# Experts written out for TensorE, and zeros multiplied in its waits

### What is the reference?

```python
x = x + tanh(g_xattn[0]) * attention(layernorm(x), ctx, mask, Wq, bq, Wk, bk, Wv, bv)
xt = layernorm(x).reshape(T, D)
scores = softmax(einsum('td,ed->te', xt, Wr))
k_scores, k_ids = top_k(scores, 2)
k_w = k_scores / (k_scores.sum(-1, keepdims=True) + eps)
combine = sum(one_hot(k_ids, E) * k_w[..., None], axis=1)
h = relu(einsum('td,efd->etf', xt, Wg)) * einsum('td,efd->etf', xt, Wu)
out = einsum('te,etd->td', combine, einsum('etf,edf->etd', h, Wd))
x = x + tanh(g_ffn[0]) * out
```

### What was edited?

TensorE's loop over pairs of experts becomes a Python loop, so that the program holds experts 1 to 7 one behind the other; the loop over blocks in each stays. The 36 zeros now stand ahead of the ranks in each of the four batch steps, 26 stand behind them, and 7 stand behind the second and the third group of transposes of each step. Another 54 stand behind the last list; they write to another PSUM bank, and wait until ScalarE has read the router's scores from it.

```diff
-WARM = 36
+WARM_PICK = 36
+WARM_EXPS = 26
+WARM_TURN = 7
+WARM_LAST = 54
...
+        warm_last = ps[:, 0, 0:256]
...
-            def keep_warm(n, listing=False):
+            def keep_warm(n, listing=False, o=warm_ps):
 
                 for _ in range(n):
                     if listing:
                         pe.matmul(ids_ps, warm_in[:, 0:P], warm_in[:], start=False, stop=False)
                     else:
-                        pe.matmul(warm_ps, warm_in[:, 0:P], warm_in[:], start=True, stop=True)
+                        pe.matmul(o, warm_in[:, 0:P], warm_in[:], start=True, stop=True)
...
             for a in range(NB):
                 for i in range(PAIRS):
                     turn_exps(a, i)
+                    if i in (1, 2):
+                        keep_warm(WARM_TURN, listing=a > 1)
...
                     list_tokens(a - 1)
+                keep_warm(WARM_PICK, listing=a > 0)
                 rank_tokens(a)
-                if a + 1 < NB:
-                    keep_warm(WARM, listing=a > 0)
+                keep_warm(WARM_EXPS, listing=a > 0)
             pe.wait_ge(ranks_read, NB)
             pe.matmul(ranks[:, 0:E], ones[:], picked_before[:], start=True, stop=True).then_inc(counted, 1)
             list_tokens(NB - 1)
+            pe.wait_ge(router_read, NG * NB)
+            keep_warm(WARM_LAST, o=warm_last)
...
             expert(0, 0, first=True)
-            with pe.Fori(0, E // 2 - 1) as pair:
-                expert(pair * 2 + 1, 1)
-                expert(pair * 2 + 2, 0)
-            end, both = expert(E - 1, 1)
+            for e in range(1, E):
+                end, both = expert(e, e % 2)
```

### What does the profiler show before the change?

How to read it: one execution, slowest core, us unless ns; L and a number is a source line. 1 busy time by engine, 2 the same in 40 slices (tenths; PEclk the granted TensorE clock), 3 DMA queues, 4 the chain that set the end, 5 groups by cost and what they waited for, 6 DMA issues and landing times.

```text
span 838.3 us, 15820 instructions
## 1 busy us (share of the span) xinstructions
PE 772.3 (92%) x5881; PEld 734.7 (88%) x5882; DVE 423.2 (50%) x1027; ACT 309.3 (37%) x591; POOL 236.6 (28%) x330
## 2 busy tenths in 40 slices
PE   8997997559999999999989999999997999999991
PEld 6675775339999999999979999999997999999991
DVE  4357797746543364455336443345433554543431
ACT  2505375415332343344324323234322443433330
POOL 1010110021433334333324332334332343333422
PEclk9678697559999999999999999999999999999996
DMA  8820206220522115222412511112521142221111
GB/s 318 298 101 1 102 27 228 102 79 14 189 32 31 27 27 189 32 33 65 138 26 38 182 28 29 25 27 38 181 32 27 25 143 71 32 32 27 29 25 24
DMA packets 27956, 64.42 MB, mean 77 GB/s; under 512 B 3408, under 2 KB 21456, under 8 KB 25360
## 3 DMA queue, kind: packets, MB, share of 16 engines
q1 hardware_dynamic: 13280, 44.02, 13.9%
q0 software_dynamic: 13920, 19.45, 13.9%
q10 hardware_dynamic: 720, 0.46, 0.2%
HBM read 45.69 MB, written 18.22 MB: 76 GB/s over the span
## 4 chain that ended last, share of the span: by engine, by line
PE 84%; DVE 5%; ACT 3%; issue 3%; DMA 1%; POOL 0%; DVEq 0%; POOLq 0%; ACTq 0%
PE ps L1083 24%; PE ps L1084 24%; PE ps L1085 24%; PE ps L1180 5%; PE ps L1253 2%; DMA out_padded<-y_sb,meta 1%; PE ps L1091 1%; PE ps L1158 1%; DVE stats L722 1%; ACT col_step L609 1%; ACT sc L578 1%; PE ps L1170 1%; PE ps L1133 1%; PE ps L1093 1%; PE ps L1160 1%
## 5 line engine op out<-in xcount | busy, mean ns | idle before, releaser
L1083 PE MATMUL ps<-xt_hi,w_hi 128*128 128x256 f32 x1152 | 329.1, 286 | 10.9 <-issue 8.6
L1084 PE MATMUL ps<-xt_lo,w_hi 128*128 128x256 f32 x1152 | 328.2, 285 | 0.0
L1085 PE MATMUL ps<-xt_hi,w_lo 128*128 128x256 f32 x1152 | 327.3, 284 | 0.0
L1083 PEld LDWEIGHTS ps<-xt_hi,w_hi 128*128 128x128 f32 x1152 | 221.3, 192 | 12.7 <-issue 9.9
L1085 PEld LDWEIGHTS ps<-xt_hi,w_lo 128*128 128x128 f32 x1152 | 222.0, 193 | 0.0
L1084 PEld LDWEIGHTS ps<-xt_lo,w_hi 128*128 128x128 f32 x1152 | 221.6, 192 | 0.0
L1030 DVE SCALAR_TENSOR_TENSOR ht<-ps,u_sb 128x512 f32<-128x512 f32 x144 | 99.2, 689 | 203.0 <-ACT u_sb L670 201.7
L670 ACT COPY u_sb<-ps 128x512 f32<-128x512 f32 x144 | 84.7, 588 | 259.1 <-PE ps L1085 212.1
L1083 PE MATMUL ps<-w_hi,ht_hi 128*128 128x256 f32 x536 | 154.1, 287 | 1.3 <-DVE ht_lo L1035 1.3
L1084 PE MATMUL ps<-w_lo,ht_hi 128*128 128x256 f32 x536 | 150.9, 282 | 0.0
L1085 PE MATMUL ps<-w_hi,ht_lo 128*128 128x256 f32 x536 | 150.7, 281 | 0.0
(11 more groups left out here) (174 smaller groups left out, 605.5 us busy)
## 6 DMA issues: line engine op xcount, KB each, us to landing
w_raw<-in_w_experts SPq DMA_DIRECT2D x16, 1536.0 KB, 6.3
rows_dram<-rows SPq DMA_DIRECT2D x4, 1056.0 KB, 4.1
x_e<-in_x SPq DMA_DIRECT2D x4, 1024.0 KB, 14.8
xt<-in_x_t SPq DMA_DIRECT2D x4, 1024.0 KB, 10.3
out_padded<-x_e SPq DMA_DIRECT2D x4, 1024.0 KB, 6.6
out_padded<-y_sb,meta POOLq DMA_INDIRECT x72, 3.8
block_rows<-rows_dram,meta POOLq DMA_INDIRECT x68
prep_in<-in_w_small SPq DMA_DIRECT2D x1, 872.0 KB, 5.1
```

What stands on the lines that cost most here:

```text
L1083: pe.matmul(o, lhs[0], rhs[0], start=first, stop=False)
L1084: pe.matmul(o, lhs[0], rhs[1], start=False, stop=False)
L1085: return pe.matmul(o, lhs[1], rhs[0], start=False, stop=last)
```

### How long did it take before?

| | before |
|---|---|
| time of the profiled execution | 840.14 us |
| its span, first to last instruction | 838.3 us |
| mean granted clock of TensorE | 0.930 |
| TensorE busy | 772.3 us (92%) |
| VectorE busy | 423.2 us (50%) |
| TensorE in the chain that ended last | 84% |
| TensorE, wait for the picks ahead of the ranks | 15.5 us in 4 waits |
| TensorE, wait for ScalarE's exponentials in `turn_exps` | 5.9 us in 8 waits |
| the three groups of 36 matmuls of zeros in the batch steps | 5.54, 5.76 and 5.39 us |
| TensorE, wait ahead of the first block's transposes | 6.8 us |

### What did the forecast say?

TensorE sets the end, busy almost without a break in the expert stage. From 830.0 us, -12 (jump back), -3 (last list) and +3.5 (batch steps) gave about 818.5; it predicted 818 us, range 807 to 826.

### Faster or slower?

Run time went down by 2.9%.

The kernel after took 811.45 us (median of ten executions, 804.09 to 815.84), the kernel before 840.58 us (median of ten beside it and ahead of it, 829.65 to 843.68). The ratio of the means is 0.9707, with a 95% interval of 0.9643 to 0.977; it leaves out the two slowest executions of before. The kernel is faster by 2.9%.

What follows compares the result with a forecast made beforehand.

Steps and rivals of the forecast that it cites:

- the case it gave a chance of 0.32: Whole kernel: the change makes it faster by over 2%, against 0.66 for within 2% and 0.02 for slower.
- the strongest other outcome: Whole kernel: the median run has one of the two attention clock drops, zeros remove it, ending near 812 us.
- The jump back, -12 us: Expert stage: writing experts out removes idle times of 4.13 and 4.32 us and 3.4 us of low clock.
- The zeros behind the last list, -3 us: First block's start: 54 zeros keep the clock up, saving about 4 us, but may delay first transposes by 1 us.
- The fear that the zeros end late: Behind the last list: 54 zeros at 0.15 us take about 8 us and may push first transposes back 1 us.
- The batch steps, +3.5 us: Batch steps: gain in steps 1 and 3 near 0 against the median; zeros between transposes cost about 0.5 us a step.
- Step 0, +2 us within that term: Batch step 0: the zeros between the transposes, run at half clock, cost about 2 us.

### Why the prediction held, and which step of it failed

The kernel went from 840.58 to 811.45 us. The main cause is twofold, and the halves are almost equal. In the expert stage, 15.0 of the 31.9 us between the profiled executions: TensorE no longer jumps back from the end of a pair of experts to its start, which cost an idle time of 4.13 and of 4.32 us and the low clock behind each; 2.7 us of the 15.0 are the first block at full clock. In the first stage, 16.9 us: groups of zeros keep or bring back TensorE's full clock, whose mean there rose from 0.75 to 0.93; 7.4 of these us are in batch step 0, where 14 zeros between the transposes bring it back. With the experts written out and nothing else the kernel took 827.9 us against 841.36; with the zeros and nothing else 821.78.

The prediction said 818 us with a range of 807 to 826, two chances in three for a change within 2%. The time lies in the range; the change of 2.9% is the case it gave a chance of 0.32. That the time came so close is in part luck: the forecast started from 830.0 us, 10.5 below the median of ten executions, and took off 11.5 us where the medians differ by 29.1. The two misses partly cancel. It named 812 us as the strongest other outcome, reached by removing one drop of the clock from a run at 830 us; the number was met, but from a run at 840 us and by more than one drop.

- *The jump back, -12 us.* It read two idle times of 8.45 us and 3.4 us of low clock, and took the backward jump of the long loop as their cause, since the short loop inside an expert shows none. That held: writing the experts out alone won 13.5 us, putting the loop back into the kernel after lengthened its expert stage by 15.3 us, and with a loop of two turns in place of three exactly one idle time was left, 4.26 us, where the loop turns back. Why the long jump stalls is not shown. The first instruction queue moved one packet (0.02 MB) just ahead of each stall in the kernel before, and with the experts written out it moves more of them in all (36 against 24) with no stall. The Trainium skill ("Advanced Engine Details and Errata", Control Flow Timing) puts a branch at about 0.05 to 0.11 us; no gap shows at the short loop's jumps, but at this one the traces have 4.1 to 4.4 us, so for this jump the measured wait counts and not that figure.
- *The zeros behind the last list, -3 us.* The gap between the kernels grew by 16.9 - 16.3 = 0.6 us from the last ranks to the first expert matmul, and the first block took 5.9 in place of 8.6 us up to its second group of transposes: 3.3 us. The fear that the zeros end late was wrong in size, as 54 of them took 6.06 us and not 8: the 0.15 us apiece came from groups that ran partly at half clock. Leaving them out, in a kernel that had a loop of two turns besides, cost 2.2 us from the first to the second group of transposes.
- *The batch steps, +3.5 us.* This is the step that failed, in sign. It saw 11.5 us to win in steps 1 and 3 of the profiled execution (its 6.2 us a step would be 12.4) and set them to zero, because that execution took 840.14 us and the median of three was 830.04: "I take it that the median run has mostly lost nothing there". Over ten executions the median was 840.58 us; the profiled one was typical, and two of the first three were of the faster kind. Against an execution near 830 us the kernel after wins about 19 us, against one near 841 about 30. From the transposes of step 1 to the last ranks the kernel won (162.34 - 74.84) - (146.07 - 67.47) = 8.9 us: 6.0 in step 1, 6.5 in step 3, and 3.6 given back in step 2, where the clock now falls within the attention. How this is shared out differs from execution to execution: of seven profiles with the new zeros, five lose the clock within step 1's attention too.
- *Step 0, +2 us within that term.* It priced 14 zeros at half clock as a cost. They took 3.1 us and brought the clock back ahead of the attention, which went from 14.29 to 7.70 us; step 0 ended 7.4 us earlier. Without the zeros between the transposes the kernel took 818.85 us, and in its profile 6.7 of the 10.7 us lost ahead of the experts were in step 0. The prediction asked what zeros cost at half clock, and not whether they end it.

So the forecast of 818 us came out 6.5 us high: the two terms of the jump and of the last list were about right, and the term of the batch steps, with step 0 in it, was wrong in size and in sign.

Why zeros bring the clock back in step 0 is in part open. In the kernel before TensorE was busy without a break from 35.5 to 52.0 us at a granted clock of 0.50; the attention, 14.29 us of it, works on 77 rows. All five profiles with zeros over 128 rows in step 0 have the full clock back ahead of the attention; the four others, three without zeros there and one with zeros over 77 rows, do not. The type did not matter: with the zeros of step 0 in fp32 the kernel took 812.64 us, the same as in fp16. With those fp32 zeros over 77 rows in place of 128, as many and filling the same waits without a break, the profiled execution stayed at 0.50 through 52 us and its attention took 14.28 us again. But that was the slowest of four executions, and two of them (806.62 and 812.06 us) lost nothing against 128 rows. So a busy TensorE did not by itself bring the clock back, and that the rows in use make the difference is suggested by one profile and not shown. The Trainium skill ("TensorE: Matmul & The Clock Gate", What's actually happening) says that the slow clock is the default and that the gate follows how busy the array has lately been. The traces do not agree with it if "busy" is read from the busy column: of 12 us TensorE was busy for 12.00 in both executions, at 0.50 with 77 rows and at 1.00 with 128.

Of the other zeros, the 36 ahead of the ranks carry nothing that was measured: without them the kernel took 810.57 us (809.39 to 811.64), though 15.4 us of waits came back. What keeps the clock in step 3 was not told apart: it held with the zeros ahead of the ranks left out and with those between the transposes left out, and fell in the two profiles that had neither. What the 26 zeros behind the ranks give was not tried by itself.

### What carries over to other kernels?

Look at the granted clock by stage before counting busy time: a stretch at 0.50 with TensorE fully busy is worth up to half its length (14.29 us became 7.70), and a few matmuls of zeros over all 128 rows ahead of it can bring the clock back. An idle time of several microseconds put down to issue, at the turn of a long loop, went here when the loop was written out. Take zeros out group by group: the groups of 36 ahead of the ranks gave nothing that was measured. And where executions differ by more than the effect, three of them do not tell which is the median: the profiled one was at 840 us, and so were 19 of the 31 executions of the kernel before, the other 12 being near 830.

### What did the runs show of the hardware that was not expected?

- In the kernel before TensorE stayed at half clock through 16.5 us without an idle time in the records (35.5 to 52.0 us), of which the first 14.29 us were matmuls on 77 rows. With 128-row zeros ahead of them, 3.1 us in fp16 or 4.9 us in fp32, the clock was back before they began.
- A jump back over two experts' code came with 4.1 to 4.4 us of idle time each of the five times it was seen, and the jump over one block showed no gap.
- The kernel before ran in 829.5 to 843.7 us with nothing changed, and its mean clock, from 0.944 down to 0.924, followed the time.
